# A recurrent FitzHugh-Nagumo kernel: q kept in SBUF, its square in a PSUM bank of its own, and copies of q that no longer wait for the cubic

**Profile.** The page is one execution under the profiler, slowest core; times in us unless marked ns, Lnnn a source line. Parts: engine busy times, 40 slices in busy tenths (PEclk is TensorE's granted clock), DMA queues, the critical chain, the costliest instruction groups (busy, mean ns, idle before and its releaser), DMA issues.

```text
span 1565.5 us, 112181 instructions
## 1 busy us (share of the span) xinstructions
PE 1390.2 (89%) x41237; PEld 1261.1 (81%) x41237; DVE 1409.6 (90%) x12441; ACT 1200.3 (77%) x8073; POOL 1170.6 (75%) x3842
## 2 busy tenths in 40 slices
PE   5888998889989899998989898998989998899987
PEld 5887888888888888888878888888888888788886
DVE  6998999899999999999989989999899999899997
ACT  5777777777777777777777777777777777777776
POOL 4777777777777777777777777777777777777775
DMA  1000000000000000000000000000000000000000
GB/s 50 4 18 18 18 18 5 18 18 18 18 6 16 18 18 18 19 4 18 18 18 18 5 18 18 18 18 11 12 18 18 18 18 5 18 18 18 11 6 16
DMA packets 9820, 25.02 MB, mean 16 GB/s; under 512 B 548, under 2 KB 552, under 8 KB 9272
## 3 DMA queue, kind: packets, MB, share of 16 engines
q1 hardware_dynamic: 9272, 17.86, 4.4%
HBM read 9.47 MB, written 8.39 MB: 11 GB/s over the span
## 4 chain that ended last, share of the span: by engine, by line
DVE 64%; ACT 25%; issue 9%; PE 1%; DMA 0%; ACTq 0%; POOL 0%; DVEq 0%
DVE pre L532 16%; ACT t_hilo L333 15%; DVE t_hilo L500 13%; DVE rough L540 10%; DVE tf_ps L518 5%; ACT tf_ps L336 4%; DVE q_raw L550 4%; DVE q_all L495 4%; DVE r_new L536 4%; DVE tf_ps L515 3%; DVE q_ps L550 2%; DVE y_nat L559 2%; ACT hd L321 2%; DVE t_lo_top L500 2%; ACT q_v L328 1%
## 5 line engine op out<-in xcount | busy, mean ns | idle before, releaser
L248 PE MATMUL g_hi<-t_hilo,w_hi 128*128 128x16 f16 x8192 | 499.8, 177 | 151.7 <-ACT t_hilo L333 134.5
L333 ACT ACTIVATE t_hilo<-rough 128x32 f16<-128x32 f32 x2048 | 390.7, 227 | 260.4 <-DVE rough L540 193.1
L248 PEld LDWEIGHTS g_hi<-t_hilo,w_hi 128*128 128x128 f16 x8192 | 377.0, 106 | 264.0 <-ACT t_hilo L333 236.1
L248 PE MATMUL g_ps<-t_hilo,w_lo 128*128 128x16 f16 x8192 | 478.9, 174 | 2.4 <-issue 2.1
L248 PE MATMUL g_ps<-t_hilo,w_hi 128*128 128x32 f16 x8192 | 408.0, 190 | 1.7 <-issue 1.4
L500 DVE CUSTOM_DVE_ANT_1 t_hilo<-tf_ps,t_hilo 128x32 f16<-128x32 f32 x2048 | 307.4, 187 | 100.7 <-ACT tf_ps L336 34.3
L248 PEld LDWEIGHTS g_ps<-t_hilo,w_lo 128*128 128x128 f16 x8192 | 376.9, 104 | 2.8 <-issue 2.0
L248 PE MATMUL g_low<-t_hilo,w_lo 128*128 128x16 f16 x8192 | 369.5, 174 | 1.2 <-issue 1.2
L248 PE MATMUL g_low<-t_hilo,w_hi 128*128 128x16 f16 x8192 | 369.3, 174 | 0.0
L248 PEld LDWEIGHTS g_ps<-t_hilo,w_hi 128*128 128x128 f16 x8192 | 302.7, 106 | 16.8 <-issue 1.5
L248 PEld LDWEIGHTS g_low<-t_hilo,w_lo 128*128 128x128 f16 x8192 | 297.7, 104 | 1.3 <-issue 1.3
(11 more groups left out here) (83 smaller groups left out, 2717.0 us busy)
## 6 DMA issues: line engine op xcount, KB each, us to landing
x_nat<-in_x SPq DMA_DIRECT2D x32, 256.0 KB
out<-y_nat SPq DMA_DIRECT2D x32, 256.0 KB
c_nat<-in_L_cond_coupling SPq DMA_DIRECT2D x1, 1024.0 KB, 5.7
cond_nat<-in_cond SPq DMA_DIRECT2D x1, 32.0 KB, 5.3
bias_nat<-in_L_cond_bias SPq DMA_DIRECT2D x1, 2.0 KB
```

The costliest lines, as they stand in the source:

```text
L248: return pe.matmul(out, w[:, k, j * P:(j + 1) * P], rhs, start=first, stop=False, skip_group_check=True)
L333: act.activation(t_hi(n, h), half(rough, h), ACT.Tanh, scale=one_over_s).then_inc(th_ready[h], 1)
```

**Timings so far.**

| what | value |
|---|---|
| time, median of 3 | 1567.93 us (1567.01 to 1568.15) |
| profiled execution: time, span | 1567.62 us, 1565.5 us |
| granted TensorE clock | 1.0 |
| busy: PE, PEld | 1390.2 us (89%), 1261.1 us (81%) |
| busy: DVE, ACT, POOL | 1409.6 us (90%), 1200.3 us (77%), 1170.6 us (75%) |
| idle time of ACT until the cubic ended, before `q_m` | 78.8 us |
| one square, ACT: PSUM to SBUF (k = 1 to 3), SBUF to PSUM (k = 0) | 219 ns, 207 ns |
| one write of half of q, DVE: to PSUM, to SBUF | 199 ns, 191 ns |
| chain that ended last, by engine | DVE 64%, ACT 25%, issue 9%, PE 1% |

**Task.**

```python
DT = 0.01; EPSILON = 0.08; ALPHA = 0.7; BETA = 0.8; CLAMP = 20.0

def _derivative(q, p, drive, coupling, bias):
    i_couple = jnp.tanh(q) @ coupling.T
    dq = q - q ** 3 / 3.0 - p + drive + i_couple + bias
    dp = EPSILON * (q + ALPHA - BETA * p)
    return (dq, dp)

def _rk4_step(q, p, drive, coupling, bias):
    dq1, dp1 = _derivative(q, p, drive, coupling, bias)
    dq2, dp2 = _derivative(q + 0.5 * DT * dq1, p + 0.5 * DT * dp1, drive, coupling, bias)
    dq3, dp3 = _derivative(q + 0.5 * DT * dq2, p + 0.5 * DT * dp2, drive, coupling, bias)
    dq4, dp4 = _derivative(q + DT * dq3, p + DT * dp3, drive, coupling, bias)
    q_next = q + DT / 6.0 * (dq1 + 2 * dq2 + 2 * dq3 + dq4)
    p_next = p + DT / 6.0 * (dp1 + 2 * dp2 + 2 * dp3 + dp4)
    return (jnp.clip(q_next, -CLAMP, CLAMP), jnp.clip(p_next, -CLAMP, CLAMP))

# q, p start as cond (16, 512); x is (16, 256, 512); coupling (512, 512), bias (512,)
x = x + trace_of_q(scan over the 256 steps of x)
```

**Change tried.**

`q_raw` becomes `q_at`, which holds q in SBUF for all four stages; the tanh, the cubic, `r_new` and the scaled copies read it there. The square goes always to `sq_ps`, a single PSUM bank; `sq` in SBUF and the two banks of `q_ps` are gone. The two waits for `a_ready[1]` ahead of the copies of q are taken out.

```diff
@@ buffers
-        q_raw = sb("q_raw", [P, J, B])[:, :, :]
+        q_at = sb("q_at", [P, J, B])[:, :, :]
-        sq = sb("sq", [P, J, B])[:, :, :]
-        tf_bank, q_bank = ps("tf_ps", 2), ps("q_ps", 2)
+        tf_bank, sq_bank = ps("tf_ps", 2), ps("sq_ps")
-        tf_ps, a_ps, q_ps = columns(tf_bank, 0), columns(tf_bank, B), columns(q_bank, 0)
+        tf_ps, a_ps = columns(tf_bank, 0), columns(tf_bank, B)
+        sq_ps = sq_bank[:, 0:F].rearrange("p (j b) -> p j b", j=J)
-        setup_ps = q_bank[:, 0:F + J]
+        setup_ps = sq_bank[:, 0:F + J]
@@ ScalarE
-                    act.activation(half(tf_ps, h), half(q_raw, h) if k == 0 else half(q_ps, h), ACT.Tanh,
+                    act.activation(half(tf_ps, h), half(q_at, h), ACT.Tanh,
                                    scale=one_over_s).then_inc(tf_ready[h], 1)
-            def square(dst, src):
-                act.activation(dst, src, ACT.Square, scale=one_over_s).then_inc(sq_ready, 1)
+            def square():
+                act.activation(sq_ps, q_at, ACT.Square, scale=one_over_s).then_inc(sq_ready, 1)
...
-                square(q_ps, q_raw)
+                square()
...
                 tanhs(n + 1, 1)
-                square(sq, q_ps)
-                act.wait_ge(a_ready[1], n + 2)
-                scaled(t["q1_m"], q_ps, TWICE_R2[2]).then_inc(q1_m_ready, 1)
-                scaled(t["q1_c"], q_ps, 1.0).then_inc(q1_c_ready, 1)
+                square()
+                scaled(t["q1_m"], q_at, TWICE_R2[2]).then_inc(q1_m_ready, 1)
+                scaled(t["q1_c"], q_at, 1.0).then_inc(q1_c_ready, 1)
...
                 tanhs(n + 2, 2)
-                square(sq, q_ps)
+                square()
                 act.wait_ge(q1_c_ready, step + 1)
                 scaled(t["q1_v"], t["q1_c"], R_GAIN[2]).then_inc(q1_v_ready, 1)
                 act.wait_ge(eq_ready, step + 1)
                 scaled(t["z"], t["eq"], THIRD).then_inc(z_ready, 1)
-                act.wait_ge(a_ready[1], n + 3)
-                scaled(t["q2_v"], q_ps, R_GAIN[3]).then_inc(q2_v_ready, 1)
-                scaled(t["q2_x"], q_ps, Q2_SHARE).then_inc(q2_x_ready, 1)
+                scaled(t["q2_v"], q_at, R_GAIN[3]).then_inc(q2_v_ready, 1)
+                scaled(t["q2_x"], q_at, Q2_SHARE).then_inc(q2_x_ready, 1)
...
                 tanhs(n + 3, 3)
-                square(sq, q_ps)
+                square()
@@ VectorE
-                dve.scalar_tensor_tensor(q0_of(step), q_raw, q_top[:, 0:1], q_least, ALU.min,
+                dve.scalar_tensor_tensor(q0_of(step), q_at, q_top[:, 0:1], q_least, ALU.min,
                                          ALU.max).then_inc(q_clipped, 1)
...
-                    ins = dve.scalar_tensor_tensor(of(a_ps), of(q_ps), TOP_SQUARE if step else 3.0e38, of(q0_of(step)),
+                    ins = dve.scalar_tensor_tensor(of(a_ps), of(sq_ps), TOP_SQUARE if step else 3.0e38, of(q0_of(step)),
                                                    ALU.min, ALU.mult)
                 else:
-                    ins = dve.scalar_tensor_tensor(of(a_ps), of(sq), -LAST_EDGE if k == K - 1 else -3.0, of(q_ps),
+                    ins = dve.scalar_tensor_tensor(of(a_ps), of(sq_ps), -LAST_EDGE if k == K - 1 else -3.0, of(q_at),
                                                    ALU.add, ALU.mult)
...
-                dve.scalar_tensor_tensor(dst, q_ps, by, addend, ALU.mult, ALU.add).then_inc(ready, 1)
+                dve.scalar_tensor_tensor(dst, q_at, by, addend, ALU.mult, ALU.add).then_inc(ready, 1)
...
-                dst = half(q_raw, h) if k == K - 1 else half(q_ps, h)
-                dve.scalar_tensor_tensor(dst, g_low[h], G_TIMES[k] / LO, half(rough, h), ALU.mult,
+                dve.scalar_tensor_tensor(half(q_at, h), g_low[h], G_TIMES[k] / LO, half(rough, h), ALU.mult,
                                          ALU.add).then_inc(q_ready[h], 1)
```

More of the change, by code:

```diff
@@ L481, in _ @@
                                   ALU.mult).then_inc(rough_ready[h], 1)
-                dve.tensor_scalar(half(q_raw, h), half(cond_ps, h), s_up[:, 0:1], None,
+                dve.tensor_scalar(half(q_at, h), half(cond_ps, h), s_up[:, 0:1], None,
                                   ALU.mult).then_inc(q_ready[h], 1)
```

**Forecast.** Two loops of almost one length, VectorE's and TensorE's, were taken to set each stage, with slack in VectorE's. 1567.9 + 1.5 us for slower tanhs = 1569.4, say 1569.5 us, range 1561 to 1583.

**After the run.** The kernel now needs 0.55% more time.

The changed kernel takes 1575.70 us (median of 5, 1574.70 to 1577.09), the kernel before 1567.05 us (median of 5): a ratio of 1.0055, with a 95% interval of 1.0040 to 1.0069. It is 8.65 us slower, 34 ns for each of the 256 steps. The profiled execution took 1575.70 us with a span of 1573.5 us.

The account below looks back on a forecast made before the run.

Parts of the forecast that it names:

- two loops of almost one length: Each of 1,024 stages: one loop over VectorE's cubic, one over TensorE's last `g_low` product, both ending in the `t_hilo` tanhs.
- The slack: VectorE loop, up to the second `t_hilo` tanh: about 0.06 us spare behind k = 1, 0.04 behind k = 2 and 3.
- The removed wait: ScalarE's wait before `q_m`, 78.8 us in all, on no path; copies move 0.3 us forward and gain nothing.
- The late square: ScalarE, k = 1 to 3: wider spacing from SBUF, square ends some 0.025 us later, cubic slips by about 0.02 us.
- What of it the slack hides: VectorE loop: the cubic's slip of about 0.02 us stays inside the slack, so it adds nothing to the time.
- the term for the TensorE loop: Tanhs of k = 1 to 3 read SBUF, 182 ns instead of 180: 768 x 2 ns = 1.5 us.
- The way over to 1589 us, with no slack: If the TensorE loop doesn't hide the slip, 768 x 0.025 us = 19 us more; slower in general had chance 0.35.

**Why the prediction was right on the direction and small on the size.**

Times below with no run named are means over 60 steps of the traces of the two kernels, in stages k = 1 to 3, the ones whose q moved. Each stage takes two tanhs of q on ScalarE, one for each half; VectorE's `split_tanh` makes the low part from each; and the second `split_tanh` releases the fifth of six groups of TensorE's products. Both loops end in the pair of `t_hilo` tanhs of the next stage. Runs on different chips are compared by their ratio to the kernel before on the same chip.

**What bounds a stage.** The prediction said that two loops of almost one length set each stage, one over VectorE's cubic, one over TensorE's last products, and that the VectorE loop has slack. This holds. With TensorE relieved (the last eight of its 40 products of a stage left out), the kernel before falls from 1568.7 to 1523.3 us and the changed one from about 1577 (1.0055 times 1568.7) to 1556.5 us. The slack was read too large, though: 0.06 us behind k = 1 and 0.04 behind k = 2 and 3, from how long a pair of `t_hilo` tanhs takes. A tanh that waits also runs longer, 229 ns instead of 213. By the starts the slack was 38, 24 and 25 ns.

**The removed wait.** The prediction said that ScalarE's wait for the cubic, 78.8 us in all, was on no path and that its end gains nothing. For the kernel before the trace agrees, though that kernel was not run without the wait, and there was little to spare: the scaled copy `q_c` of q ended 0.11 us before the write of q that it holds up, and in the run with the waits put back such a write starts 0.10 us after the copy. What the prediction didn't see is that the other half of the change makes the wait dear: copies from SBUF take 240 to 257 ns instead of 218 to 223. With the two waits put back into the changed kernel it took 1.0146 times the kernel before, against 1.0055 without them. So leaving them out is worth about 14 us there, and this is why moving q out of PSUM costs 0.55% and not 1.5%.
With q still in PSUM and no waits, ScalarE's copies and VectorE's cubic could read one bank at the same time; that was not tried. The Trainium skill, "PSUM — Partial Sum Buffer", section "PSUM bank collisions raise a hardware error", says that any two engines that access one bank and quadrant at the same time collide, reads included; no run here shows it.

**The late square.** The prediction put the square 25 ns later and the cubic about 20, inside the slack, from ScalarE's wider spacing between operations that read SBUF. The mechanism is right, the size too small. The square ends 50, 30 and 32 ns later in k = 1 to 3, the cubic starts 36, 30 and 30 ns later and takes 3 to 8 ns more, and the next `t_hilo` tanh comes 45, 33 and 36 ns later. That is 7 to 11 ns more than the slack. With TensorE relieved in both kernels, the second tanh of q in k = 2 starts 123 ns after the first with q in SBUF and 83 with q in PSUM, and the square another 119 and 94 ns later. By the Trainium skill, "Perfetto Trace Analysis", section "Optimizing Scalar/DVE Operations", ScalarE's overhead per instruction is about 93 ns on SBUF and 51 on PSUM, by which the two would be, as an estimate, 42 ns apart; the 40 ns between the tanhs agree, the 25 ns ahead of the square are fewer.

**What of it the slack hides.** The prediction said: all, since the TensorE loop covers it. With TensorE relieved the changed kernel is 33.3 us slower than the one before, in full it is 8.65 us slower, so most of the slip is indeed hidden. The rest of the slip would stick out over the old TensorE loop, but TensorE's end has moved by about as much: the second `t_hilo` tanh now starts 136 to 137 ns after the first, and 136 is its distance where it waits for nothing. The two loops are level. Squares of half the width (taken in k = 1 to 3 of the first half of q only) tell them apart. They bring the cubic of the changed kernel to within 8 ns of its old place and the next first `t_hilo` tanh to 953 to 957 ns, 6 to 18 ns behind its old place and inside the old slack. The kernel still took 1575.3 us, 1.0047 times the kernel before where the changed kernel is 1.0055, while the same in the kernel before changed nothing (1568.1 against 1568.1 us). The late cubic adds 1.3 us by the ratios, within their intervals.

**The step that was too small.** It is the term for the TensorE loop: 1.5 us, for tanhs of 182 instead of 180 ns. The prediction let the second tanh of q slip, on the way to the square, and did not follow it into TensorE. That tanh starts 38, 19 and 18 ns later in k = 1 to 3. The second `split_tanh` reads its result; it takes 192 ns instead of 187, its read-out starts 6 to 7 ns later, and this is what releases the fifth group of TensorE's products. The group starts 6 to 7 ns later, and the last weight load of a stage ends 4, 9 and 8 ns later, some 22 ns a step or 5.5 us. The first tanh of q, the term that was counted, adds 2 to 4 ns in each of three stages, from its start to the first `split_tanh` (211 to 213 ns, 212 to 215 and 212 to 215): 9 ns a step, 2.3 us. Together the TensorE loop is about 7.8 us longer, where 1.5 were reckoned.

**The main cause of the 8.65 us.** Reading q from SBUF makes the second tanh of q late, and the second `split_tanh`, which waits for it, holds up the second half of TensorE's products, whose end releases the next stage: 5.5 us, with 2.3 us more from the first tanh of q. With the cubic nearly back in place by narrow squares, TensorE alone sets the second `t_hilo` tanh, it starts 7 to 9 ns later than in the kernel before in each of the three stages, and nearly all of the loss is still there. The late fifth group goes with where q lies and with nothing else that was varied: it starts at 371 to 376 ns in all five kernels with q in SBUF, also with the waits back and with the square written to SBUF, and at 364 to 369 ns in the three with q in PSUM. In the same five the second `split_tanh` takes 191 to 193 ns, in the other three 185 to 188.
Two things stay open. No run made that group punctual with q in SBUF, so whether the late cubic, which by itself would put the second `t_hilo` tanh just as late, would then cost as much isn't known. And that the 5 ns of the `split_tanh` come from a result that has only just arrived was not tried by itself.

**The forecast.** It was the same or slightly slower, 1569.5 us. Measured were 1575.7 us, inside the range. The slip of the cubic was larger than reckoned and the slack smaller; that this cost next to nothing of its own is partly luck, since the TensorE loop had become longer by about as much as the slip stood out. The way over to 1589 us, with no slack, was the right one to fear: with TensorE relieved in both kernels the change costs 33.3 us, where 19 were reckoned.

**What to carry to other kernels.**

Where two loops of nearly one length meet, follow a later signal to every reader, not only to the one for which you looked it up: the tanh that was late had a reader on the other loop. Small ScalarE operations that stand one behind another on the path are better off reading PSUM here: 25 to 40 ns for each step is more than the 8 ns that VectorE saves in writing to SBUF. Read the slack of an operation from when it starts and not from how long it takes, as one that waits also ran longer here. When a wait looks free, look at how far its last reader is from its deadline; 0.01 us of room is used up by the next change.

**What the runs showed of the hardware.**

- An operation that had to wait for a signal was not only later but took longer. ScalarE's second `t_hilo` tanh takes 229 ns after a wait for TensorE and 213 without one (the last eight of 40 products left out), and lets the next one start after 140 instead of 124 ns. VectorE's second `split_tanh` takes 192 ns where it starts 32 ns after the end of the tanh that it reads (q in SBUF) and 187 where 48 to 66 ns lie between (q in PSUM); the first one, which always starts some 32 ns after its tanh in these stages, takes 192 in both kernels.
- A square over 64 columns takes 219 ns from PSUM to SBUF, 206 from SBUF to PSUM and 239 from SBUF to SBUF.
- The cubic with both inputs in SBUF took 371 ns where it began just behind a sum of Pool and 234 where Pool was idle. With its square in PSUM it took 233 ns beside the same sum.
- The granted clock in the records was 1.0 (the 2.4 GHz level) for the profiled kernel before and 0.504 (the 1.2 GHz level) for the changed one, and yet a `g_hi` product takes 177 ns in both, and executions of the changed kernel with a record of 1.0 (1574.7 to 1577.1 us) are no faster than those with 0.504 (1575.0 and 1575.7 us). The record explains nothing of the difference here.
